# A graph network's last stage: the neighbour product on node rows, inside the pass of the last norm

## The chip, the cores and the metric

One core of a Trainium2 chip runs the whole program. The metric is the device time of one execution in microseconds, as the median of the runs. The core has five engines with instruction streams of their own: TensorE (PE; its weight loads are shown apart as PEld), VectorE (DVE), ScalarE (ACT), GpSimd (POOL) and SyncE (SP), which here only issues DMAs. They are ordered against each other by semaphores alone; within an engine, instructions run in the order of the program.

## The reference

Four graph layers, each with a layer norm and a relu ahead and a residual around it, on 10,000 nodes of 512 features and 5,000 edges. The change concerns the last:

```python
def _L3_gnn_ref(feature, src, dst, W, b):
    neigh = jax.ops.segment_sum(feature[src], dst, num_segments=n)
    degs = jax.ops.segment_sum(jnp.ones_like(dst, dtype=feature.dtype), dst, num_segments=n)
    hk_neigh = neigh / jnp.maximum(degs, 1.0)[:, None]
    hk = jnp.concatenate([feature, hk_neigh], axis=-1) @ W + b
    return jax.nn.relu(hk)
...
h = jnp.maximum(_layernorm(x, axis=-1), 0.0)
x = x + _L3_gnn_ref(h, src, dst, L3_gnn_W, L3_gnn_b)
```

W has two halves: the upper one multiplies a node's own row, the lower one the mean of its neighbours' rows. Since the product is linear, the lower half may be multiplied before or after rows are picked and summed.

## The kernel before

Nodes are worked in 79 tiles (NT) of 128 rows, edges in 40 tiles (ET) of 125. The node rows stay in SBUF in `kept` (79 x 512 per partition) from the second layer on. A DRAM tensor `table` has regions for messages per edge (MSG), and two regions for node rows (GA, GB).

Each product in 32-bit precision is a **split product**: the operand is turned (4 transposes of 128x128, `turn`, L624), ScalarE writes its rounded part (`split_z_hi`, kz_hi, L1395), DVE the rest (`split_z_lo`, kz_lo, L1390), and TensorE adds 4 x 3 matmuls of 128x512 (`dense`, L617 to L619: lo by w_hi, hi by w_lo, hi by w_hi). The weights are split the same way from `raw` (L933, L939). The **neighbour sum** gathers, with an indirect DMA issued by GpSimd (`wide_gather`, L609, a ring of three buffers rr), the source row of one edge per slot, and multiplies it with a 128x128 selection matrix (`select` on DVE, L1362; `summed` on TensorE, L1372). `mix` (L1380) adds that sum, times dinv, to kept.

The stages, one after the other: ... G1, G2, G3 (the three products of the third layer; G3 also adds the residual), G4, SE, F.

- **G3** (`gcn_*`), per tile on TensorE: turn of the next tile, split product, neighbour sum of the tile three ahead. The products, scaled, go through tb to region GA.
- **G4** (`last_norm_*`): the neighbour sum of the third layer's last product and the norm of the fourth layer. Per tile: gather, sum, mix, statistics (L1065, L1069, eps L1073), power and shift on GpSimd (rs_k L1077, nb_k L1081), then ScalarE writes relu(norm) to tb (L1802) and SP writes it to region GB.
- **SE** (`sage_edge_*`), 40 edge tiles: GpSimd gathers the source rows from GB, TensorE turns them and multiplies by the lower half of W, ScalarE copies the result from PSUM to tb (L1853), SP writes it to MSG.
- **F** (`sage_node_*`), 79 node tiles: relu(norm) anew from kept (L1889), turn, split product with the upper half of W, gather of edge rows from MSG by slot_edge, neighbour sum, then three DVE steps with the bias (b_row), the mean and the residual, and the write of the output.

The order of the work is written out by hand in the loops of each engine. The loop of SP's queue in G4 loads first the lower half of W and the bias, then issues the 79 writes, then loads the upper half of W. The third layer's stages show the form that the change takes over:

Of the kernel before, what the change touches and what calls it, by code (L numbers as in the profile page):

```python
# [19 lines left out]
def build(nc, a, out):  # L20
# [29 lines left out]
    with ExitStack() as ctx:  # L50
# [293 lines left out]
        plan_ring("SE", "kg", ET, 3)
        plan_ring("SE", "kput", ET, 2)
        for name in ("kt", "kzhi", "kzlo", "kmm", "ktb"):
            plan("SE", name, ET)
# [1446 lines left out]

        def last_norm_scalar(act):
            split_raw(act, "SE", "G3kmm", NT, raw)
            landed(act, "G3kput", NT, 2)
            for t in range(NT):
                act.wait_ge(*at("G4pow_k", 2 * t + 2))
                if t >= 2:  # L1800
                    act.wait_ge(*at_dma("G4kput", t - 2, 2))
                nc.scalar.activation(tb[:, t % 2, :], kept[:, t, :], ACT.Relu, scale=rs_k[:, t:t + 1],  # L1802
                                     bias=nb_k[:, t:t + 1]).then_inc(S("G4gh"), 1)

        def last_norm_vector(dve, is_crowded):
# [3 lines left out]
            split_lo(dve, "SE", w_hi, w_lo, raw, 0, KC)  # L1809
            for t in range(NT + 1):  # L1810
                if t < NT:
                    mix(dve, "G4", t)
                if t >= 1:
                    n, i = t - 1, (t - 1) % 2
# [15 lines left out]


        def sage_edge_sync(sp):
            for k in range(ET):
                sp.wait_ge(*at("SEktb", k + 1))
                sp.dma_start(rows_of(table, k, MSG), tb[:, k % 2, :]).then_inc(S(f"SEkput{k % 2}"), 16)

        def sage_edge_pool(pool):
            landed(pool, "G4kput", NT, 2)
            for k in range(ET):
                wide_gather(pool, "SE", k, GB + NR, src_b)  # L1840

        def sage_edge_scalar(act):
            landed(act, "G4kput", NT, 2)
            for k in range(-1, ET + 1):
                if k + 1 < ET:
                    act.wait_ge(*at("SEkt", k + 2))
# [214 lines left out]
```

## Time and profile before

| | us |
|---|---|
| median of 3 runs (4041.48 to 4042.71) | 4042.26 |
| the profiled execution | 4046.18 |
| its span, first to last instruction | 4044.5 |
| PE busy | 3721.0 (92%) |
| DVE busy | 2709.5 (67%) |
| ACT busy | 2001.1 (49%) |
| POOL busy | 1508.8 (37%) |
| granted TensorE clock, mean | 0.947 |

The profiled execution is slightly longer than the median of the runs. Busy shares are averages over stages with different limits; the page also cuts the span into 40 equal slices of 101.1 us and prints, for each, the busy tenths of the engines and the clock granted to TensorE. A clock of 1.0 is 2.4 GHz, one of 0.5 is 1.2 GHz; values in between are means over a stretch. DMA-issuing and semaphore instructions are not counted as busy.

### The profile page before, as it was taken

How to read it: one execution, taken by the hardware profiler on the slowest of the kernel's cores; microseconds unless marked ns; L12 is line 12 of the kernel's file. 1: busy time of each engine (PE TensorE's matmuls, PEld its weight loads, DVE VectorE, ACT ScalarE, POOL GpSimd, SP SyncE). 2: the span in 40 equal slices, each digit the busy share in tenths (PEclk: the TensorE clock that was granted, in tenths of full speed). 3: DMA queues.
4: the chain of work that ended last, by engine and by line, in shares of the span. 5: the costliest groups of instructions: out<-in, count | busy, mean ns of one | idle time of the engine just before them, and what ended most of it. 6: DMA issues, size and time to landing. Idle time of an engine off the chain costs nothing.

```text
span 4044.5 us, 50240 instructions
## 1 busy us (share of the span) xinstructions
PE 3721.0 (92%) x16481; PEld 2769.3 (68%) x16481; DVE 2709.5 (67%) x5366; ACT 2001.1 (49%) x3200; POOL 1508.8 (37%) x1787
## 2 busy tenths in 40 slices
PE   6899977999999989898899889999999996789999
PEld 5677765777777765686488568877767771157777
DVE  7656545999999978645844887755556665532776
ACT  4666664565565547545744667742222222223332
POOL 3443103566566546102500532222225556642222
PEclk9999988999999999999999989999999995579999
DMA  3233212222222227223222346643335554443222
GB/s 112 78 101 110 98 72 93 89 85 92 85 89 91 83 82 257 97 99 101 67 94 98 99 135 217 217 140 99 97 114 163 159 158 138 135 151 129 97 98 94
DMA packets 262774, 466.52 MB, mean 115 GB/s; under 512 B 64491, under 2 KB 64747, under 8 KB 262515
## 3 DMA queue, kind: packets, MB, share of 16 engines
q1 hardware_dynamic: 201074, 349.85, 25.6%
q0 software_dynamic: 61440, 113.43, 10.3%
q8 instruction: 137, 2.24, 0.2%
q14 instruction: 123, 1.00, 0.1%
HBM read 298.20 MB, written 248.79 MB: 135 GB/s over the span
## 4 chain that ended last, share of the span: by engine, by line
PE 76%; DVE 7%; issue 5%; ACT 4%; DMA 4%; POOL 2%; POOLq 0%; DVEq 0%; ACTq 0%; SPq 0%
PE acc L617 17%; PE acc L619 17%; PE acc L618 17%; PE yps L1372 9%; PE tps L624 7%; DMA rr<-table,slot_src 3%; PE acc L1314 2%; DVE st_all L1471 1%; DVE kept L1380 1%; POOL rr L609 1%; PE yps L624 1%; PE acc L624 1%; ACT rows L755 1%; PE acc L794 1%; PE acc L796 1%
## 5 line engine op out<-in xcount | busy, mean ns | idle before, releaser
L617 PE MATMUL acc<-w_hi,kz_lo 128*128 128x512 f32 x2056 | 840.8, 409 | 29.9 <-DVE kz_lo L1390 28.0
L619 PE MATMUL acc<-w_hi,kz_hi 128*128 128x512 f32 x2056 | 809.8, 394 | 0.0
L618 PE MATMUL acc<-w_lo,kz_hi 128*128 128x512 f32 x2056 | 805.4, 392 | 0.0
L1372 PE MATMUL yps<-rr,sel 128*128 128x512 f32 x1106 | 668.3, 691 | 131.5 <-DMA rr<-table,slot_src 110.4
L609 POOL DMA_INDIRECT rr<-table,slot_src x395 | 408.4, 1034 | 860.8 <-issue 591.9
L1395 ACT ACTIVATE kz_hi<-tps 128x512 fp32r<-128x512 f32 x356 | 213.0, 599 | 847.2 <-PE tps L624 847.1
L1380 DVE SCALAR_TENSOR_TENSOR kept<-yps,dinv,kept 128x512 f32<-128x512 f32 x474 | 355.3, 750 | 393.7 <-PE yps L1372 393.5
L617 PEld LDWEIGHTS acc<-w_hi,kz_lo 128*128 128x128 f32 x2056 | 389.5, 189 | 100.9 <-issue 27.4
L619 PEld LDWEIGHTS acc<-w_hi,kz_hi 128*128 128x128 f32 x2056 | 388.8, 189 | 87.7
L618 PEld LDWEIGHTS acc<-w_lo,kz_hi 128*128 128x128 f32 x2056 | 390.6, 190 | 72.9 <-issue 0.2
L1372 PEld LDWEIGHTS yps<-rr,sel 128*128 128x128 f32 x1106 | 202.2, 208 | 303.2 <-DMA rr<-table,slot_src 240.0
L624 PEld LDWEIGHTS tps<-ident,kept 128*128 128x128 f32 x1580 | 198.3, 141 | 211.6 <-issue 139.7
L1390 DVE TENSOR_TENSOR kz_lo<-tps,kz_hi 128x512 fp32r<-128x512 f32 x198 | 137.0, 692 | 266.5 <-ACT kz_hi L1395 266.4
L1077 POOL TENSOR_TENSOR ln_rs<-ln_mv,minus_half 128x1 f32<-128x1 f32 x237 | 131.5, 555 | 465.1 <-DVE ln_mv L1073 465.0
L1390 DVE TENSOR_TENSOR kz_lo<-kept,kz_hi 128x512 fp32r<-128x512 f32 x158 | 109.4, 692 | 226.5 <-ACT kz_hi L1395 226.5
L624 PE MATMUL tps<-ident,kept 128*128 128x128 f32 x1580 | 238.8, 274 | 1.2 <-DVE kept L1380 1.2
L1395 ACT ACTIVATE kz_hi<-kept 128x512 fp32r<-128x512 f32 x158 | 99.8, 632 | 222.7 <-PE acc L619 222.7
L1529 ACT ACTIVATE kept<-kept,bn_bias,bn_scale 128x512 f32<-128x512 f32 (+1 forms) x240 | 190.5, 799 | 24.9 <-DVE bn_bias L1510 24.9
L1362 DVE TENSOR_SCALAR sel<-iota_row,slot_node 128x128 f32<-128x128 f32 x553 | 197.8, 362 | 6.3 <-DMA table<-tb_buf 6.3
L1460 ACT ACTIVATE kept<-tps 128x512 f32<-128x512 f32 x237 | 141.6, 597 | 85.5 <-PE tps L624 79.1
L1446 ACT ACTIVATE kept<-kept,dinv 128x512 f32<-128x512 f32 x237 | 168.3, 713 | 27.9 <-DMA table<-kept 16.0
L1077 POOL TENSOR_TENSOR rs_k<-mv_k,minus_half 128x1 f32<-128x1 f32 x158 | 87.7, 555 | 251.7 <-DVE mv_k L1073 249.1
(242 smaller groups left out, 8156.8 us busy)
## 6 DMA issues: line engine op xcount, KB each, us to landing
table<-tb SPq DMA_DIRECT2D x356, 256.0 KB, 3.2
table<-kept SPq DMA_DIRECT2D x158, 256.0 KB, 2.0
x_d<-y_buf SPq DMA_DIRECT2D x79, 256.0 KB, 3.4
table<-tb_buf SPq DMA_DIRECT2D x79, 256.0 KB, 3.5
kept<-table SPq DMA_DIRECT2D x79, 256.0 KB, 4.3
rr<-x_d SPq DMA_DIRECT2D x79, 256.0 KB, 2.9
x_d<-kept SPq DMA_DIRECT2D x79, 256.0 KB, 3.2
x_in<-x_d SPq DMA_DIRECT2D x79, 256.0 KB, 2.9
```

Of the source, the lines that this page charges most:

```text
L609: return pool.indirect_dma_start(dest, None, table[:, :], bass.IndirectOffsetOnAxis(ap=col, axis=0), bounds_check=table.shape[0] - 1, oob_ ...
L617: pe.matmul(y, lo[:, cs], wh[:, w_at + c, :], start=open_ and c == 0, stop=False)
L618: pe.matmul(y, hi[:, cs], wl[:, w_at + c, :], start=False, stop=False)
L619: last = pe.matmul(y, hi[:, cs], wh[:, w_at + c, :], start=False, stop=close and c == KC - 1)
L624: last = pe.transpose(bank[:, c * P:(c + 1) * P], source[:, c * P:(c + 1) * P], ident[:, :])
L1077: pool.tensor_tensor(rs, var, minus_half[:, 0:1], ALU.pow).then_inc(S(key), 1)
L1362: dve.tensor_scalar(sel[:, t % 2, :], iota_row[:, :], slot_node[:, t:t + 1], None, ALU.is_equal)\
L1372: pe.matmul(yps[t % 2][:, :], sel[:, t % 2, :], rr5[:, t % 5, :] if agg else rr[:, t % 3, :], start=True, stop=True)\
L1380: dve.scalar_tensor_tensor(out=kept[:, t, :], in0=yps[t % 2][:, :], scalar=dinv[:, t:t + 1], in1=kept[:, t, :], op0=ALU.mult, op1=ALU.add) ...
L1390: dve.tensor_tensor(lo, source, hi.bitcast(F32), ALU.subtract).then_inc(S(p_ + "kzlo"), 1)
L1395: nc.scalar.activation(kz_hi[:, t % 2, :], source, func).then_inc(S(p_ + "kzhi"), 1)
L1529: nc.scalar.activation(r, r, ACT.Relu, scale=bn_scale[:, c:c + 1], bias=bn_bias[:, c:c + 1])\
```

## The change

The edge pass SE is gone. The split product with the lower half of W is done in the pass of G4, for every node tile: relu(norm) goes to b_row, one single buffer, which TensorE turns; kz_hi, kz_lo, the product and a copy to tb follow, and SP writes the product, in place of relu(norm), to region GB. F gathers the finished node rows by slot_src_b from there, one per edge slot, in place of edge rows by slot_edge. On TensorE four neighbour sums and a turn now stand ahead of a loop of turn, product and the sum of the tile four ahead. The bias of the last layer is loaded to b_row only after all turns and writes of G4, and the upper half of W behind the fifth write. The cut diff (plans of semaphores and the calls of the removed functions are left out):

```diff
         def last_norm_sync(sp):
             sp.wait_ge(*at("G3kow", NT))
-            sp.dma_start(raw[:, :, :], chunks(a[L3 + "W"][D:2 * D, :])).then_inc(S("SEwl"), 16)
+            sp.dma_start(raw[:, :, :], chunks(a[L3 + "W"][D:2 * D, :])).then_inc(S("G4wl"), 16)
+            for t in range(NT):
+                sp.wait_ge(*at("G4ktb", t + 1))
+                sp.dma_start(rows_of(table, t, GB), tb[:, t % 2, :]).then_inc(S(f"G4kput{t % 2}"), 16)
+                if t == 4:
+                    sp.wait_ge(*at("G4wlo", KC))
+                    sp.dma_start(raw[:, :, :], chunks(a[L3 + "W"][0:D, :])).then_inc(S("Fwl"), 16)
+            sp.wait_ge(*at("G4kt", NT))
             sp.dma_start(b_row[:, :], bcast(a[L3 + "b"])).then_inc(S("Fbrow"), 16)
-            for t in range(NT):
-                sp.wait_ge(*at("G4gh", t + 1))
-                sp.dma_start(rows_of(table, t, GB), tb[:, t % 2, :]).then_inc(S(f"G4kput{t % 2}"), 16)
-            sp.wait_ge(*at("SEwlo", KC))
-            sp.dma_start(raw[:, :, :], chunks(a[L3 + "W"][0:D, :])).then_inc(S("Fwl"), 16)
...
+        def last_norm_h(act, t):
+            act.wait_ge(*at("G4pow_k", 2 * t + 2))
+            if t >= 1:
+                act.wait_ge(*at("G4kt", t))
+            nc.scalar.activation(b_row[:, :], kept[:, t, :], ACT.Relu, scale=rs_k[:, t:t + 1],
+                                 bias=nb_k[:, t:t + 1]).then_inc(S("G4gh"), 1)
+
         def last_norm_scalar(act):
-            split_raw(act, "SE", "G3kmm", NT, raw)
+            split_raw(act, "G4", "G3kmm", NT, raw)
             landed(act, "G3kput", NT, 2)
-            for t in range(NT):
-                act.wait_ge(*at("G4pow_k", 2 * t + 2))
-                if t >= 2:
-                    act.wait_ge(*at_dma("G4kput", t - 2, 2))
-                nc.scalar.activation(tb[:, t % 2, :], kept[:, t, :], ACT.Relu, scale=rs_k[:, t:t + 1],
-                                     bias=nb_k[:, t:t + 1]).then_inc(S("G4gh"), 1)
+            last_norm_h(act, 0)
+            for t in range(-1, NT + 1):
+                if t + 1 < NT:
+                    act.wait_ge(*at("G4kt", t + 2))
+                    split_z_hi(act, "G4", t + 1, tps[(t + 1) % 2][:, :], ACT.Copy)
+                if t + 2 < NT:
+                    last_norm_h(act, t + 2)
+                if t >= 1:
+                    n = t - 1
+                    act.wait_ge(*at("G4kmm", n + 1))
+                    if n >= 2:
+                        act.wait_ge(*at_dma("G4kput", n - 2, 2))
+                    nc.scalar.activation(tb[:, n % 2, :], acc[n % 4][:, :], ACT.Copy).then_inc(S("G4ktb"), 1)
...
-            for t in range(NT + 1):
-                if t < NT:
-                    mix(dve, "G4", t)
-                if t >= 1:
-                    n, i = t - 1, (t - 1) % 2
+            for t in range(-4, NT):
+                if 0 <= t + 1 < NT:
+                    split_z_lo(dve, "G4", t + 1, tps[(t + 1) % 2][:, :])
+                n, i = t + 4, t % 2
+                if n < NT:
+                    mix(dve, "G4", n)
+                if 2 <= n + 2 < NT:
+                    select(dve, "G4", n + 2)
+                if n < NT:
+                    dve.wait_ge(*at("G4kmix", n + 1))
+                    ln_stats(dve, "G4ln_k", n, st_k[:, i, :], kept[:, n, :])
                     if n >= 2:
                         dve.wait_ge(*at("G4pow_k", 2 * n - 2))
                     ln_moments(dve, "G4ln_k", n, st_k[:, i, :], mv_k[:, i, :])
-                if t + 2 < NT:
-                    select(dve, "G4", t + 2)
-                if t >= 1:
                     ln_eps(dve, "G4ln_k", n, mv_k[:, i, 1:2])
...
+        def last_norm_turn(pe, t):
+            pe.wait_ge(*at("G4gh", t + 1))
+            if t >= 2:
+                pe.wait_ge(*at("G4kzlo", t - 1))
+            turn(pe, tps[t % 2], b_row).then_inc(S("G4kt"), 1)
 
         def last_norm_tensor(pe, is_crowded):
             spill_tensor(pe, 6, rr, sel, is_crowded)
+            for t in range(3):
+                summed(pe, "G4", t, "kmix")
+            last_norm_turn(pe, 0)
+            summed(pe, "G4", 3, "kmix")
+            pe.wait_ge(*at("G4wlo", KC))
             for t in range(NT):
-                summed(pe, "G4", t, "kmix")
-
-
-        def sage_edge_sync(sp):
...
+                if t + 1 < NT:
+                    last_norm_turn(pe, t + 1)
+                dense(pe, "G4", t, ("ktb",))
+                if t + 4 < NT:
+                    summed(pe, "G4", t + 4, "kmix")
...
         def sage_node_pool(pool, is_crowded):
-            landed(pool, "SEkput", ET, 2)
-            spill_pool(pool, 7, GA, edge_row, rr, is_crowded)
+            landed(pool, "G4kput", NT, 2)
+            spill_pool(pool, 7, GB + NR, src_b, rr, is_crowded)
             for t in range(NT):
-                wide_gather(pool, "F", t, GA, slot_edge)
+                wide_gather(pool, "F", t, GB + NR, slot_src_b)
```

## Rows read from the trace of the kernel before

**Rows 1.** The page's part on slices: granted clock of TensorE, tenths, 40 slices.

```profile
PEclk9999988999999999999999989999999995579999
```

**Rows 2.** Busy time of each engine by stretch, then granted clock and DMA.

```profile
core 0: us, PE busy (x) PEld busy (x) DVE busy (x) ACT busy (x) POOL busy (x), PEclk, DMA share, GB/s
2500.00:2700.00 200.00, 191.58 (x1012) 158.33 (x1011) 145.67 (x300) 122.98 (x193) 46.11 (x99) 0.98 0.60 196
3342.00:3348.00 6.00, 5.25 (x6) 1.79 (x6) 5.61 (x13) 1.20 (x3) 1.69 (x3) 0.57 0.13 40
3348.00:3354.00 6.00, 2.82 (x4) 0.80 (x4) 3.03 (x10) 2.36 (x3) 4.42 (x8) 0.72 0.38 123
3354.00:3568.00 214.00, 151.56 (x149) 36.70 (x148) 124.35 (x370) 60.02 (x75) 140.23 (x221) 0.52 0.41 136
3578.00:3586.00 8.00, 6.72 (x19) 5.35 (x20) 1.38 (x2) 1.19 (x2) 2.02 (x3) 0.50 0.40 118
3586.00:3711.00 125.00, 124.80 (x622) 102.76 (x620) 26.30 (x38) 42.11 (x78) 34.78 (x35) 1.00 0.48 154
3718.00:3723.00 5.00, 5.00 (x13) 3.89 (x14) 0.69 (x1) 0.78 (x2) 0.15 (x1) 0.54 0.11 34
```

**Rows 3.** Waits from 3345 to 3560 us: total, times, longest.

```profile
PEld yps L1372 <- DMA rr<-table,slot_src: 175.7, 73, 4.3
```

**Rows 4.** The chain that ended last, in stage G4: start, duration, what.

```profile
3411.67 2.09 PE yps L1372 x2
3416.41 4.21 DMA rr<-table,slot_src
```

**Rows 5.** Timeline at the seams to G3 and G4: start, duration, engine, line.

```profile
3001.11 0.39 PE L619 MATMUL acc<-w_hi,kz_hi 128*128 128x512 f32 x1
...
3015.70 0.50 PE L617 MATMUL acc<-w_hi,kz_lo 128*128 128x512 f32 x1 [0.98 <-DVE kz_lo L1387]
...
3332.81 0.39 PE L619 MATMUL acc<-w_hi,kz_hi 128*128 128x512 f32 x1
...
3342.29 5.25 PE L1372 MATMUL yps<-rr,sel 128*128 128x512 f32 x6 [9.09 <-DMA rr<-table,slot_src]
...
3345.26 0.69 DVE L1065 BATCH_NORM_STATS2 st_k<-kept 128x6 f32<-128x512 f32 x1
```

**Rows 6.** Timeline at the seam to F: last product of SE, first of F.

```profile
3710.41 0.39 PE L619 MATMUL acc<-w_hi,kz_hi 128*128 128x512 f32 x1
...
3717.74 0.80 PE L617 MATMUL acc<-w_hi,kz_lo 128*128 128x512 f32 x1 [0.53 <-DVE kz_lo L1390]
```

**Rows 7.** Timeline of TensorE over one tile of G3.

```profile
3311.74 0.60 PE L624 MATMUL tps<-ident,kept 128*128 128x128 f32 x4
...
3312.09 0.47 PE L617 MATMUL acc<-w_hi,kz_lo 128*128 128x512 f32 x1
...
3314.94 1.02 PE L1372 MATMUL yps<-rr,sel 128*128 128x512 f32 x2
...
3315.80 0.60 PE L624 MATMUL tps<-ident,kept 128*128 128x128 f32 x4
```

**Rows 8.** The page's groups of kz_hi and kz_lo: count, busy us, mean ns, idle before.

```profile
L1395 ACT ACTIVATE kz_hi<-tps 128x512 fp32r<-128x512 f32 x356 | 213.0, 599 | 847.2 <-PE tps L624 847.1
...
L1390 DVE TENSOR_TENSOR kz_lo<-tps,kz_hi 128x512 fp32r<-128x512 f32 x198 | 137.0, 692 | 266.5 <-ACT kz_hi L1395 266.4
```

**Rows 9.** Timeline of one norm in G4: eps on DVE, then the relu.

```profile
3355.35 0.14 DVE L1073 TENSOR_SCALAR mv_k<-mv_k 128x1 f32<-128x1 f32 x1
...
3356.54 0.81 ACT L1802 ACTIVATE tb<-kept,nb_k,rs_k 128x512 f32<-128x512 f32 x1 [2.46 <-POOL nb_k L1081]
```

**Rows 10.** DMA issues from 3000 us on: count, KB each, median us to landing.

```profile
table<-tb SPq DMA_DIRECT2D x199, 256.0 KB, 2.1
...
raw<-in_L_gnn_W SPq DMA_DIRECT2D x3, 1024.0 KB, 6.1
...
b_row<-in_L_gnn_b SPq DMA_DIRECT2D x2, 256.0 KB, 6.2
```

More of the change, by code:

```diff
@@ L293, in build @@
             plan(w_, "wlo", KC)
-        for w_ in ("G1", "G2", "G3", "SE", "F"):
+        for w_ in ("G1", "G2", "G3", "G4", "F"):
             plan(w_, "wl", 16)
@@ L341, in build @@
         plan_ring("G4", "kput", NT, 2)
-        for name, total in (("ln_k", NT), ("ln_ko", 2 * NT), ("pow_k", 2 * NT), ("gh", NT)):
+        for name, total in (("ln_k", NT), ("ln_ko", 2 * NT), ("pow_k", 2 * NT), ("gh", NT), ("kt", NT), ("kzhi", NT),
+                            ("kzlo", NT), ("kmm", NT), ("ktb", NT)):
             plan("G4", name, total)
[L344 to L347, printed above, removed]
         plan_ring("F", "kg", NT, 3)
@@ L1350, in wide_gather @@
             if t >= 3:
-                pool.wait_ge(*at(p_ + ("kt" if p_ == "SE" else "ks"), t - 2))
+                pool.wait_ge(*at(p_ + "ks", t - 2))
             take(pool, rr[:, t % 3, :], table[0:end, :], col[:, t:t + 1]).then_inc(S(f"{p_}kg{t % 3}"), 16)
@@ L1808, in last_norm_vector @@
             select(dve, "G4", 1)
[L1809 to L1814 removed]
+            split_lo(dve, "G4", w_hi, w_lo, raw, 0, KC)
+            for t in range(-4, NT):
[9 more added lines that the diff above has]
+                    ln_stats(dve, "G4ln_k", n, st_k[:, i, :], kept[:, n, :])
                     if n >= 2:
@@ L1826, in last_norm_tensor @@
         def last_norm_tensor(pe, is_crowded):
             spill_tensor(pe, 6, rr, sel, is_crowded)
-            for t in range(NT):
-                summed(pe, "G4", t, "kmix")
-        def sage_edge_sync(sp):
[L1833 to L1846, printed above, removed]
-                    split_z_hi(act, "SE", k + 1, tps[(k + 1) % 2][:, :], ACT.Copy)
-                if k >= 1:
-                    n = k - 1
-                    act.wait_ge(*at("SEkmm", n + 1))
-                    if n >= 2:
-                        act.wait_ge(*at_dma("SEkput", n - 2, 2))
-                    nc.scalar.activation(tb[:, n % 2, :], acc[n % 4][:, :], ACT.Copy).then_inc(S("SEktb"), 1)
@@ L1855, in sage_edge_vector @@
-        def sage_edge_vector(dve):
-            for k in range(ET):
-                split_z_lo(dve, "SE", k, tps[k % 2][:, :])
-        def sage_edge_turn(pe, k):
-            pe.wait_ge(*at_dma("SEkg", k, 3))
-            if k >= 2:
-                pe.wait_ge(*at("SEkzlo", k - 1))
-            turn(pe, tps[k % 2], rr[:, k % 3, :]).then_inc(S("SEkt"), 1)
-        def sage_edge_tensor(pe):
-            pe.wait_ge(*at("SEwlo", KC))
-            sage_edge_turn(pe, 0)
-            for k in range(ET):
-                if k + 1 < ET:
-                    sage_edge_turn(pe, k + 1)
-                dense(pe, "SE", k, ("ktb",))
+            for t in range(3):
+                summed(pe, "G4", t, "kmix")
@@ L1892, in sage_node_scalar @@
         def sage_node_scalar(act):
-            split_raw(act, "F", "SEkmm", ET, raw)
+            split_raw(act, "F", "G4kmm", NT, raw)
             act.wait_ge(*at("Fwlo", KC))
@@ L1954, in wide_sync @@
             last_norm_sync(sp)
-            sage_edge_sync(sp)
             sage_node_sync(sp)
```

7 lines of the change are left out of this document (removed).

## The prediction

> **What bounds the kernel now.** I read the clock line of the page first, then the table by stretches, then the waits and the chain inside the one stretch that stood out, and last the timeline at the seams that the change touches. The clock line shows TensorE at nine or ten tenths almost everywhere, and 5, 5 and 7 tenths in slices 34 to 36, which begin at 33 x 101.1 = 3337 us [rows 1]. That is the pass of the last norm (stage G4). The table says the same: from 3354 to 3568 us TensorE is busy for 151.6 of 214 us at a granted clock of 0.52, that is its lower level of 1.2 GHz, while DVE is busy for 124, ScalarE for 60 and GpSimd for 140 [rows 2]. What TensorE waits for there is the gather of neighbour rows, 175.7 us in 73 waits [rows 3], and the chain alternates between a gather, 4.2 us, and a neighbour sum, 2.1 us [rows 4]. The pass has one small product per tile and for the rest a loop of latencies; TensorE's dense products do not run in it at all. They come afterwards, in the edge pass (stage SE), where TensorE is busy for 124.8 of 125 us at a clock of 1.00, its upper level of 2.4 GHz [rows 2]. So two stretches lie one behind the other, of which the first is bound by latency and the second by TensorE. From the end of the last product of stage G3 (3332.81 + 0.39 = 3333.20 us) [rows 5] to the start of the first product of the last stage F (3717.74 us) [rows 6] they take 384.5 us. Everything ahead of the first mark and behind the second is bound by TensorE and keeps its instructions.
>
> **Removed.** The edge pass with 40 gathers, 40 turns, 40 split products of 12 matmuls, 40 copies and 40 writes, and with it the seam where its first gather waited until all rows of G4 were written. All of this lies on the path: 384.5 us is the whole of what is replaced.
>
> **Added to the pass of G4, per tile.** One turn (4 transposes), one split product (12 matmuls), kz_hi and kz_lo, and a copy to tb. The relu moves from tb to b_row; the write to the table is the same one. In stage G3 the same three items of TensorE (turn, product, sum) stand in one loop, and a tile takes 3315.80 - 3311.74 = 4.06 us [rows 7], with TensorE never idle. Whether the new pass holds 4.06 us depends on the others. DVE has 124.35 us in 370 instructions, five per tile, so 74 tiles and 1.68 us a tile [rows 2], to which kz_lo adds 0.69 [rows 8]: 2.4 of 4.06 us. ScalarE has 60.02 / 74 = 0.81, and kz_hi and a copy of the same shape add 0.60 each [rows 2, 8]: 2.0 us. GpSimd has 140.23 / 74 = 1.9 us and gets nothing new [rows 2]. No engine is near 4.06.
>
> **Order matters more than load.** On DVE, kz_lo of tile t+1 now stands ahead of the mix and the norm of tile t+4. The sum of t+4 is the last thing of iteration t on TensorE. After it DVE has mix, select, stats, moments and eps, 1.68 us busy and say 2.5 with the handoffs, then kz_lo of t+2, 0.7, whose turn and kz_hi end in the meantime: 3.2 us after the sum's end. The product that needs it is that of iteration t+2 and starts 0.35 us [rows 7] + 4.06 us after the sum's end. Some 1.2 us of slack. On ScalarE the relu of t+2 waits for nb_k of t+2, whose sum ended two tiles before; from a sum's end to its nb_k are the 2.5 us of DVE and GpSimd's 1.05 [rows 9], 3.6 of 8.1 us. The relu has one buffer, b_row: it waits for the turn of t+1 and is 1.4 us (kz_hi, relu) behind it, where the next turn comes 4.06 us after. A tb copy waits for the write two tiles before, and behind it on ScalarE stand the next kz_hi and relu; two tiles are 8.1 us, the copy 0.6, its issue and a landing of 2.1 [rows 10] are under 4. SP's 1 MB weight load now goes out behind write 4 and may delay one or two writes by its landing of 6.1 us [rows 10]; the 8.1 us cover that once, and without the cover it costs 1 to 2 us, once. A gather waits for the sum three tiles before: 12.2 us for issue and landing of about 5 [rows 4]. The nearest pass with norm, turn and product in one loop, stage G1, fills most of the stretch from 2500 to 2700 us: DVE is busy there for 145.67 of 200 us, more than the 60% here, and TensorE for 96% [rows 2]. So I take 4.06 us; below is not possible since the 4.06 are TensorE's own work, above I allow 0.1 us a tile, 8 us.
>
> **The sum.** (a) Start of the pass. The first sum starts at 3342.29 and its stats at 3345.26 [rows 5]; neither is moved. The stats take 0.69 us, moments and eps about 0.45 (an estimate, out of the 1.68 us that DVE has per tile), so eps ends near 3346.4; from the end of an eps to the start of the relu are 3356.54 - 3355.49 = 1.05 us [rows 9], relu 0.81: 3348.3. Turn 0 takes 0.60, kz_hi 0.60, relu 1 0.81, and the product's first matmul starts 0.35 us behind that of its turn [rows 7]: 3348.3 + 0.1 + 0.6 + 0.6 + 0.8 + 0.5 = 3350.9, thus 17.7 us after the mark. Sum 3 fits in between. Stage G3 needed only 3015.70 - (3001.11 + 0.39) = 14.2 us [rows 5]; the rest is the norm. This holds at the upper clock. At the lower one, where the edge pass and F began (clock 0.50 from 3578 to 3586, 0.54 from 3718 to 3723 [rows 2]), two turns cost up to 0.6 us each more, and the first product up to the 2.85 us that it takes [rows 7] once more: 4.0 to 4.3 us in all. F's first matmul took 0.80 us, G3's 0.50 [rows 5, 6], so G3's clock was already up. In G4 it was 0.57, then 0.72 in the first two stretches [rows 2]. I take 19.0, bounds 17.7 and 22.
> (b) From first to last product. Stage G3: 3333.20 - 3015.70 = 317.5 us [rows 5]. The new pass has one sum fewer between the two, since four instead of three precede the loop: 317.5 - 0.9 = 316.6, bounds 316 and 324.5.
> (c) Seam to F: 3717.74 - (3710.41 + 0.39) = 6.9 us today [rows 6], the weight split and the first turn.
> (d) A new wait. b_row now holds the relu, so L3's bias goes into it only behind the last write, and DVE waits for it ahead of the first kz_lo of F. Behind the last product come the copy 0.6, two issues, 6.2 us to landing of a bias row spread over 128 partitions [rows 10], kz_lo 0.7: about 8.1 us against 6.9. Queued behind this wait on DVE are both kz_lo, and TensorE waits for them. I take +1.2, bounds 0 and 2.
> New: 19.0 + 316.6 + 6.9 + 1.2 = 343.7 us, against 384.5: 40.8 us less. The gather of F now reads node rows (slot_src_b) instead of edge rows; it has 12.2 us where the node rows of G4 landed in about 4 [rows 4], so nothing. The profiled execution took 4046.18 us (span 4044.5) and would take 4005.4; it lies 3.9 us above the median of the runs, so the median goes from 4042.26 to **4001.5 us**. By the bounds it is 4042.26 - 43.9 = 3998 to 4042.26 - 29.1 = 4013.
>
> The granted clock of the stretch from 3348 to 3354 was 0.72, with a gap of TensorE in it [rows 2]. The Trainium skill ("TensorE: Matmul & The Clock Gate", section "Why this matters for your kernels") warns that idle gaps between bursts of matmuls bring the clock back to its lower level. By that rule the start of the pass, with its gaps for the relu, runs at 1.2 GHz and the median would be about 4004.5; by the start of G3, where it was up, about 4000.
>
> **Rivals.** (A) The order stretches the tile. If on DVE the kz_lo came too late by its slack of 1.2 us plus something, every product would start late. At 4.3 us a tile it costs 0.24 x 79 = 19 us: 4020 us. For it: DVE's in-order queue with waits on TensorE, GpSimd and ScalarE in one loop. Against it: G1 has the same loop at a shorter tile. (B) Slower than before: the clock. In G4 TensorE ran at 1.2 GHz for over 200 us. If it did not come up, a tile would take twice its 4.06 us (the sum alone takes 2.1 us there [rows 4]); from 10 tiles at the lower level on, 41 us, the change loses, and all 79 would give 4001.5 + 321 = 4322 us. Against it: the edge pass began at the lower level and was at 1.00 from 3586 us on [rows 2]; in the new pass TensorE has no gap to fall in. (C) The change gives nothing, because F now is bound by its gathers: they would have to take over 11 us where about 4 are seen; 79 x 0.5 us a tile would eat the gain: 4042 us.
>
> **How the numbers follow.** Forecast 0.84; A 0.10; B 0.03; C 0.02; 0.01 for anything else. The range 3997 to 4013 is that of the bounds; it leaves out A, B and C. From no change a measurement of this kernel can tell about 0.2%, 8 us. Faster by more: the forecast and A, 0.94. Within: C and a stronger A, 0.02. Slower: B and the rest, 0.04.
>
> **What would show it.** Right: clock 1.00 from some 10 us into G4 to its end, turns 4.06 us apart, TensorE without waits for kz_lo or for the gather, no wait of ScalarE for a table write, the last product of G4 near 3668 us, the first of F near 3676. (a) is wrong if the first product isn't within 3351 to 3355; (b) if the turns are more than 4.1 us apart; (d) if DVE's first kz_lo in F isn't released by the bias. What would overturn it all: a granted clock below 0.9 in the pass, or TensorE waiting for a gather in F.

## The result, and the profile after

| | before | after | forecast |
|---|---|---|---|
| median, us (4 runs each) | 4042.49 (4041.48 to 4047.54) | 4000.52 (3998.84 to 4001.76) | 4001.5 (3997 to 4013) |
| ratio, 95% interval | | 0.9893 (0.9879 to 0.9907) | |
| the profiled execution, us | 4046.18 | 3998.84 | 4005.4 |
| its span, us | 4044.5 | 3997.2 | |
| granted clock, mean | 0.947 | 0.975 | |
| PE busy, us | 3721.0 | 3749.3 | |

The kernel is 42.0 us faster, and the forecast was 1.0 us too high. TensorE does more work than before (39 more turns and products) in less time. The clock line of the page of the changed kernel, in 40 slices of 99.9 us, stands here with the line of TensorE's busy tenths above it:

```profile
PE   6899977999999998899989889999999999999999
...
PEclk9999988999999999999999989999999999999999
```

(In the rows of after every line of the code stands a few lines earlier: the turn is L621, the sum L1369, mix L1377, kz_lo L1387, kz_hi L1392, the relu L1798, the copy to tb L1816.) The stretch of 5, 5 and 7 tenths of [rows 1] is gone: no slice from the 30th on is under nine. The table of busy time by stretch (the engines, then granted clock, DMA share and GB/s) answers to [rows 2]:

```profile
core 0: us, PE busy (x) PEld busy (x) DVE busy (x) ACT busy (x) POOL busy (x), PEclk, DMA share, GB/s
3342.00:3348.00 6.00, 4.27 (x15) 2.58 (x15) 5.41 (x14) 2.71 (x4) 4.65 (x8) 0.72 0.19 49
3348.00:3354.00 6.00, 6.00 (x28) 4.60 (x27) 3.89 (x10) 2.61 (x4) 3.87 (x7) 1.00 0.17 47
3354.00:3568.00 214.00, 214.00 (x950) 159.13 (x949) 130.73 (x316) 94.32 (x159) 102.93 (x158) 1.00 0.32 103
3668.00:3675.00 7.00, 5.94 (x18) 4.76 (x19) 1.39 (x2) 3.48 (x6) 2.51 (x3) 0.53 0.19 53
3680.00:3990.00 310.00, 310.00 (x1375) 230.54 (x1374) 216.63 (x382) 97.32 (x150) 74.83 (x75) 1.00 0.29 97
```

From 3348 us on TensorE is busy all the time at 1.00, its upper level, where it was busy for 151.56 of 214 us at 0.52 before. DVE has 130.73 us in 52.7 tiles, 2.5 us a tile (forecast 2.4), ScalarE 94.32, 1.8 (forecast 2.0). The last row is stage F, with no gap either. What is waited for in the pass, from 3352 to 3660 us (total, times, longest), answers to [rows 3]:

```profile
ACT kz_hi L1392 <- PE tps L621: 173.0, 77, 2.6
POOL rr L606 <- PE yps L1369: 124.0, 70, 1.8
DVE kept L1377 <- PE yps L1369: 106.4, 74, 1.5
PEld tps L621 <- issue: 39.2, 148, 0.3
```

Before, TensorE waited for the gather; now ScalarE, GpSimd and DVE wait for TensorE, and its weight load waits for nobody else. The timeline at the seam from G3 to G4 (start, duration, engine, line, operation, and in brackets the idle time before it and its releaser), of TensorE and DVE, answers to [rows 5]:

```profile
3329.28 0.39 PE L616 MATMUL acc<-w_hi,kz_hi 128*128 128x512 f32 x1
...
3337.16 3.42 PE L1369 MATMUL yps<-rr,sel 128*128 128x512 f32 x4 [7.49 <-DMA rr<-table,slot_src]
...
3337.62 2.50 DVE L936 TENSOR_TENSOR w_lo<-raw,w_hi 128x512 fp32r<-128x512 f32 x4 [5.98 <-ACT w_hi L930]
...
3340.03 0.75 DVE L1377 SCALAR_TENSOR_TENSOR kept<-yps,dinv,kept 128x512 f32<-128x512 f32 x1
...
3340.89 0.69 DVE L1062 BATCH_NORM_STATS2 st_k<-kept 128x6 f32<-128x512 f32 x1
...
3343.97 1.11 PE L621 MATMUL tps<-ident,b_row 128*128 128x128 f32 x4 [1.73 <-ACT b_row L1798]
...
3347.11 0.48 PE L614 MATMUL acc<-w_hi,kz_lo 128*128 128x512 f32 x1
```

The first product starts 3347.11 - 3329.67 = 17.44 us behind the last of G3. One tile in the pass, answering to [rows 7]:

```profile
3354.88 0.60 PE L621 MATMUL tps<-ident,b_row 128*128 128x128 f32 x4
...
3357.01 0.68 DVE L1387 TENSOR_TENSOR kz_lo<-tps,kz_hi 128x512 fp32r<-128x512 f32 x1
...
3357.19 0.56 POOL L1074 TENSOR_TENSOR rs_k<-mv_k,minus_half 128x1 f32<-128x1 f32 x1 [0.21 <-DVE mv_k L1070]
...
3357.85 0.27 POOL L1078 TENSOR_SCALAR nb_k<-mv_k,rs_k 128x1 f32<-128x1 f32 x1
...
3358.08 1.02 PE L1369 MATMUL yps<-rr,sel 128*128 128x512 f32 x2
...
3358.94 0.60 PE L621 MATMUL tps<-ident,b_row 128*128 128x128 f32 x4
...
3359.14 0.75 DVE L1377 SCALAR_TENSOR_TENSOR kept<-yps,dinv,kept 128x512 f32<-128x512 f32 x1 [1.44 <-PE yps L1369]
```

The turns are 4.06 us apart, and DVE idles 1.44 us a tile ahead of its mix. The seam to F, answering to [rows 6]:

```profile
3663.36 0.39 PE L616 MATMUL acc<-w_hi,kz_hi 128*128 128x512 f32 x1
...
3664.79 0.43 SPq L1781 DMA_DIRECT2D b_row<-in_L_gnn_b  x1
...
3668.43 1.94 PE L621 MATMUL tps<-ident,hf_buf 128*128 128x128 f32 x8 [4.68 <-ACT hf_buf L1876]
...
3670.25 0.69 DVE L1387 TENSOR_TENSOR kz_lo<-tps,kz_hi 128x512 fp32r<-128x512 f32 x1 [2.38 <-ACT kz_hi L1392]
...
3671.00 0.79 PE L614 MATMUL acc<-w_hi,kz_lo 128*128 128x512 f32 x1 [0.63 <-DVE kz_lo L1387]
```

It takes 3671.00 - 3663.75 = 7.25 us (the last product of G4 starts at 3663.36 and takes 0.39), and the first kz_lo of F is released by kz_hi, not by the bias. The DMA issues from 3350 us on (count, KB, median us to landing) answer to [rows 10]:

```profile
rr<-table,slot_src_b POOLq DMA_INDIRECT x79, 3.2
...
b_row<-in_L_gnn_b SPq DMA_DIRECT2D x1, 256.0 KB, 3.7
```

**Where the time went.** Between the two marks 17.44 + 316.64 + 7.25 = 341.33 us stand in place of 384.54, so 43.2 us less. The profiled executions differ by 47.3 us: 3.5 us lie ahead of the first mark (3333.20 and 3329.67), where the instructions are the same, and 0.6 us behind the second. In the profiles of the eleven experiments the first mark lies anywhere from 3327.86 to 3336.36 us, so the 3.5 us are not the change's.

### The profile page after: what moved, and what is told of

It is laid out like the page before. It is cut to its first block, busy times and chain, and to the rows that moved or that the text cites. A ratio compares the mean times of both kernels' runs of the same rounds, so it can differ in the third digit from the quotient of the medians.

```text
span 3997.2 us, 51640 instructions
## 1 busy us (share of the span) xinstructions
PE 3749.3 (94%) x17105; PEld 2858.9 (72%) x17105; DVE 2749.8 (69%) x5405; ACT 2033.7 (51%) x3278; POOL 1473.4 (37%) x1747
## 4 chain that ended last, share of the span: by engine, by line
PE 81%; DVE 7%; ACT 4%; issue 4%; DMA 2%; POOL 1%; POOLq 0%; DVEq 0%; ACTq 0%; SPq 0%
PE acc L614 18%; PE acc L616 18%; PE acc L615 18%; PE yps L1369 10%; PE tps L621 7%; PE acc L1311 2%; DVE st_all L1468 1%; DMA rr<-table,slot_src 1%; DVE kept L1377 1%; PE yps L621 1%; PE acc L621 1%; POOL rr L606 1%; ACT rows L752 1%; PE acc L791 1%; PE acc L793 1%
## 5 line engine op out<-in xcount | busy, mean ns | idle before, releaser
L614 PE MATMUL acc<-w_hi,kz_lo 128*128 128x512 f32 x2212 | 903.8, 409 | 29.4 <-DVE kz_lo L1387 27.4
L616 PE MATMUL acc<-w_hi,kz_hi 128*128 128x512 f32 x2212 | 869.0, 393 | 0.0
L615 PE MATMUL acc<-w_lo,kz_hi 128*128 128x512 f32 x2212 | 863.4, 390 | 0.0
L1392 ACT ACTIVATE kz_hi<-tps 128x512 fp32r<-128x512 f32 x395 | 235.9, 598 | 928.9 <-PE tps L621 928.8
L1369 PE MATMUL yps<-rr,sel 128*128 128x512 f32 x1106 | 590.9, 618 | 65.7 <-DMA rr<-table,slot_src 46.1
L1377 DVE SCALAR_TENSOR_TENSOR kept<-yps,dinv,kept 128x512 f32<-128x512 f32 x474 | 355.0, 749 | 404.7 <-PE yps L1369 404.5
L614 PEld LDWEIGHTS acc<-w_hi,kz_lo 128*128 128x128 f32 x2212 | 417.8, 189 | 103.7 <-issue 27.4
L616 PEld LDWEIGHTS acc<-w_hi,kz_hi 128*128 128x128 f32 x2212 | 416.6, 188 | 94.0
L615 PEld LDWEIGHTS acc<-w_lo,kz_hi 128*128 128x128 f32 x2212 | 419.0, 189 | 77.3 <-issue 0.2
L621 PEld LDWEIGHTS tps<-ident,kept 128*128 128x128 f32 x1580 | 197.7, 141 | 211.3 <-issue 137.9
L1369 PEld LDWEIGHTS yps<-rr,sel 128*128 128x128 f32 x1106 | 193.2, 192 | 127.2 <-DMA rr<-table,slot_src 56.5
L1387 DVE TENSOR_TENSOR kz_lo<-tps,kz_hi 128x512 fp32r<-128x512 f32 x237 | 163.1, 688 | 158.7 <-ACT kz_hi L1392 158.6
L606 POOL DMA_INDIRECT rr<-table,slot_src_b x158 | 159.5, 1009 | 291.1 <-PE yps L1369 240.3
L1387 DVE TENSOR_TENSOR kz_lo<-kept,kz_hi 128x512 fp32r<-128x512 f32 x158 | 109.4, 693 | 224.9 <-ACT kz_hi L1392 224.9
L621 PE MATMUL tps<-ident,kept 128*128 128x128 f32 x1580 | 238.2, 274 | 1.2 <-DVE kept L1377 1.2
L1392 ACT ACTIVATE kz_hi<-kept 128x512 fp32r<-128x512 f32 x158 | 99.8, 632 | 221.1 <-PE acc L616 221.1
```

The lines of the kernel that those rows point to most:

```text
L606: return pool.indirect_dma_start(dest, None, table[:, :], bass.IndirectOffsetOnAxis(ap=col, axis=0), bounds_check=table.shape[0] - 1, oob_ ...
L614: pe.matmul(y, lo[:, cs], wh[:, w_at + c, :], start=open_ and c == 0, stop=False)
L615: pe.matmul(y, hi[:, cs], wl[:, w_at + c, :], start=False, stop=False)
L616: last = pe.matmul(y, hi[:, cs], wh[:, w_at + c, :], start=False, stop=close and c == KC - 1)
L621: last = pe.transpose(bank[:, c * P:(c + 1) * P], source[:, c * P:(c + 1) * P], ident[:, :])
L1369: pe.matmul(yps[t % 2][:, :], sel[:, t % 2, :], rr5[:, t % 5, :] if agg else rr[:, t % 3, :], start=True, stop=True)\
```

## Experiments

Each run stands beside runs of the kernel before on the same chip (4042.9 to 4044.5 us in the median). "Start" is the time from G3's last product to G4's first, "pass" from there to G4's last, "seam" from that to the first product of F: 17.44, 316.64 and 7.25 us in the changed kernel.

**1. The product on node rows, but in a pass of its own** (`e1_own_pass`). The norm pass is that of the kernel before; behind it the rows come anew from kept, and each is turned, multiplied and written. There is no edge pass and no edge gather.

```diff
+        def edge_h(act, t):
+            if t >= 2:
+                act.wait_ge(*at("SEkt", t - 1))
+            nc.scalar.activation(rr[:, t % 2, :], kept[:, t, :], ACT.Relu, scale=rs_k[:, t:t + 1],
+                                 bias=nb_k[:, t:t + 1]).then_inc(S("SEgh"), 1)
```

> The product on node rows, as in the changed kernel, but in a pass of its own behind the pass of the last norm: no edge pass, no edge gathers or writes, the neighbour product still on 79 node tiles. Theory (the gain is that the latency-bound pass of the norm covers the product): the norm pass keeps its some 230 us, then 79 tiles at 3.20 us (turn and product at 2.4 GHz) = 253 us; from G3's last product to F's first 9 + 231 + 253 + 7 = 500 us instead of 384.5, so slower than before by 116 us, near 4158 us. Rival (the gain is the dropped edge work itself, wherever the node product stands): below 4042 us.

Measured: 4148.7 us, ratio 1.0263 (1.0228 to 1.0298). Its table by stretch, the norm pass and the new one:

```profile
3345.00:3540.00 195.00, 142.83 (x142) 34.94 (x142) 118.78 (x356) 0.00 (x0) 136.44 (x215) 0.54 0.18 51
3560.00:3810.00 250.00, 250.00 (x1241) 206.32 (x1240) 53.42 (x78) 136.49 (x230) 0.00 (x0) 0.99 0.21 81
```

The norm pass is still slow at clock 0.54, and behind it stand 79 products without a gap, from 3559.03 to 3813.48 us. Working on node rows costs time by itself (39 more products); the gain comes only from placing the products where TensorE waited. It took 489.3 us between the marks instead of 500. From G3's last product to the first of the new pass it took 227.6 us, where the kernel before has 248.0 to SE's first; the gathers landed in 3.3 us with no table write beside them, where they took 3.8. That the missing writes are the reason is likely and not shown by itself.

**2. The order on DVE** (`e2_norm_before_kz`): kz_lo of the next tile behind the whole norm of the tile four ahead.

```diff
-                if 0 <= t + 1 < NT:
-                    split_z_lo(dve, "G4", t + 1, tps[(t + 1) % 2][:, :])
                 n, i = t + 4, t % 2
...
                     ln_eps(dve, "G4ln_k", n, mv_k[:, i, 1:2])
+                if 0 <= t + 1 < NT:
+                    split_z_lo(dve, "G4", t + 1, tps[(t + 1) % 2][:, :])
```

> The changed kernel with one line moved on DVE: kz_lo of tile t+1 stands behind the mix and norm of tile t+4 instead of ahead of them; every instruction and every load stays. Theory (the order of DVE decides, rival A of the prediction is one line away): the product of t+1 has to wait for the sum of t+4, then mix to eps (about 2 us) and kz_lo 0.7, and starts about 2.5 us later than today; 78 x 2.5 = 195 us more, near 4195 us, a tile 6.6 us. Rival (only the load of an engine counts, DVE has 2.4 of 4.06 us): 4000 us.

Measured: 4214.37 us, ratio 1.0426 (1.0390 to 1.0461), with no work added. The waits from 3370 to 3540 us, then TensorE's timeline:

```profile
PEld acc L614 <- DVE kz_lo L1387: 62.8, 25, 2.5
```
```profile
3442.93 0.50 PE L614 MATMUL acc<-w_hi,kz_lo 128*128 128x512 f32 x1 [2.27 <-DVE kz_lo L1387]
...
3446.68 0.60 PE L621 MATMUL tps<-ident,b_row 128*128 128x128 f32 x4
3449.55 0.80 PE L614 MATMUL acc<-w_hi,kz_lo 128*128 128x512 f32 x1 [2.27 <-DVE kz_lo L1387]
```

Each product now waits 2.27 us for kz_lo, and a tile takes 6.6 us. At 3449.55 us the matmul takes 0.80 instead of 0.50 us: after some of these gaps the clock fell for part of a product. Ten tiles of the pass took 8.1 us, and two at its start 8.2. By an estimate from these the steady part is (6.61 - 4.06) x 79 = 201 us and the twelve tiles are 18 us more; from first to last product the pass took 526.23 us for 316.64, 209.6 more, since the last tiles wait for less. So rival A's mechanism is real, and would have turned the gain into a loss; the order of the change keeps clear of it.

**3. How much slack DVE has** (`e4_two_more_stats`, `e5_three_more_stats`): two or three more statistics per tile, whose results nobody reads.

```diff
                     ln_stats(dve, "G4ln_k", n, st_k[:, i, :], kept[:, n, :])
+                    for j in range(2):
+                        dve.bn_stats(st_x[:, i, j, :], kept[:, n, :])
```

> The changed kernel with two more statistics instructions per tile on DVE (0.69 us each, 1.37 us), result unused. In the trace of after, kz_lo ends 1.6 us ahead of the product that needs it, and DVE is idle 1.4 us a tile. Theory: slack covers 1.37 us, so 4001 us, at most 4005. Rival (DVE is already on the path somewhere): 79 x 1.37 = 108 us more, 4109 us.

> The changed kernel with three more statistics instructions per tile on DVE instead of two (2.06 us), result unused. With two, a tile still took 4.06 us and DVE's idle time ahead of the mix had gone from 1.44 to 0.46 us (its kz_lo ended about 0.6 us ahead of the product). Theory: the third, 0.69 us, uses the rest up and DVE sets the pace: 0.2 to 0.5 us a tile more, 16 to 40 us, 4020 to 4045 us. That is the point at which the change would be lost. Rival (DVE's work is hidden whatever it is): 4006 us.

Measured: 4006.62 us, ratio 0.9912 (0.9877 to 0.9946), with two; 4013.28, ratio 0.9922 (0.9903 to 0.9942), with three. Between the marks that is 19.48 + 319.16 + 7.24 and 21.23 + 321.94 + 7.24 us. Timeline with two, then with three:

```profile
3444.00 0.75 DVE L1378 SCALAR_TENSOR_TENSOR kept<-yps,dinv,kept 128x512 f32<-128x512 f32 x1 [0.46 <-PE yps L1370]
...
3445.46 1.27 DVE L1836 BATCH_NORM_STATS2 st_x<-kept 128x6 f32<-128x512 f32 x2
```
```profile
3444.78 0.60 PE L622 MATMUL tps<-ident,b_row 128*128 128x128 f32 x4
...
3445.01 0.74 DVE L1378 SCALAR_TENSOR_TENSOR kept<-yps,dinv,kept 128x512 f32<-128x512 f32 x1
...
3446.47 1.86 DVE L1836 BATCH_NORM_STATS2 st_x<-kept 128x6 f32<-128x512 f32 x3
```

Two add 1.27 us, and DVE still idles 0.46 us ahead of its mix, with turns 4.06 us apart. Three add 1.86 us, DVE has no idle time left, and the turns are 4.10 apart. So the limit lies between the two, just under 1.86 us more of DVE work per tile, and not at the 1.2 that the prediction argued. The expectation for three missed: 4013.28 us lies between its theory (4020 to 4045) and its rival (4006), and a tile grew by 0.04 us, not by 0.2 or more. Statistics back to back overlap (1.86 us, not 3 x 0.69). With two the median is over the 4005 that was expected at most. Between the marks it is 4.6 us more than in the changed kernel, nearly all of it at the start: the first turn stood behind a gap of 2.85 us, took 1.12 us, and the first product then took 3357.67 - 3352.56 = 5.11 us, where it takes 3349.96 - 3347.11 = 2.85 in the changed kernel. There the clock was still at its lower level.

**4. Clock or cover** (`e3_fill_before`, `e6_five_fill_before`): the kernel before, with idle matmuls behind each neighbour sum of G4 to hold the clock up, 14 and then 5.

```diff
                 summed(pe, "G4", t, "kmix")
+                for _ in range(FILL):
+                    pe.matmul(acc[0][:, 0:P], ident[:, :], iota_row[:, :], start=True, stop=True)
```

> The kernel before, with 14 idle 128x128 matmuls behind each neighbour sum of the norm pass, whose results nobody reads. They only keep TensorE busy. Theory (part of the pass's slowness is the clock of 1.2 GHz, in the loop gather, sum, gather): the clock comes up, a sum falls from 2.07 to 0.86 us, three tiles from about 8.7 to 7.5 us, 79 x 0.4 = 32 us less, near 4010 us. Rival (latency of the gathers alone sets the pass and the sums' length is hidden): no change, 4042 us. If the clock stays down, the fillers cost 3 us a tile at 1.2 GHz and the pass grows by some 150 us.

> The kernel before with 5 idle matmuls behind each sum of the norm pass instead of 14 (14 took 3.1 us a tile at 2.4 GHz, 0.22 each, and set the pace themselves, though the clock was 1.00). Five take 1.1 us, so TensorE has 2.0 us of work a tile, less than the pass takes. Theory (the clock is part of the pass's slowness): 3 tiles in about 7.5 instead of 8.7 us, so 79 x 0.4 = 32 us less than before, near 4010 us, if the clock comes up. Rival (the gathers' latency alone): 4042 us. If the clock stays at 1.2 GHz the fillers take 2.2 us a tile and the pass grows by up to 100 us.

Measured: with 14, 4133.66 us, ratio 1.0226 (1.0182 to 1.0269); with 5, 4027.98 us, ratio 0.9962 (0.9948 to 0.9976). The stretch from 3360 to 3540 us, with 14 and with 5:

```profile
3360.00:3540.00 180.00, 180.00 (x1359) 158.49 (x1358) 75.96 (x228) 36.59 (x45) 85.97 (x135) 1.00 0.31 100
```
```profile
3360.00:3540.00 180.00, 153.33 (x822) 107.40 (x821) 114.72 (x345) 55.50 (x69) 131.85 (x207) 1.00 0.46 151
```

With 14 the experiment missed its aim: the idle matmuls took about 3.1 us a tile (0.22 us each), filled TensorE and became the bound at 4.0 us a tile. With 5 the clock is 1.00, TensorE is not full, and a tile takes 180 / 69 = 2.6 us (345 DVE instructions, five a tile) instead of 214 / 74 = 2.9 [rows 2]. From G3's last product to SE's first it took 228.3 us instead of 248.0, 20 us less; the medians differ by 16 (4027.98 and 4044.26). So of the 42 or 43 us of the change 16 to 20 can be had by the clock alone, with the edge pass in place. In the medians that is half of the 32 that was expected: TensorE still waits for gathers in this stretch (26.4 us in 67 waits). The rest needs the cover.

**5. Idle matmuls at the two seams of the changed kernel** (`e7_fill_seams`): 32 ahead of the first sum of G4, 20 ahead of the first turn of F.

```diff
+            pe.wait_ge(*at("G3kow", 76))
+            for _ in range(FILL4):
+                pe.matmul(acc[3][:, 0:P], ident[:, :], iota_row[:, :], start=True, stop=True)
             for t in range(3):
                 summed(pe, "G4", t, "kmix")
...
             spill_tensor(pe, 7, rr, sel, is_crowded)
+            for _ in range(FILLF):
+                pe.matmul(yps[0][:, 0:P], ident[:, :], iota_row[:, :], start=True, stop=True)
```

> The changed kernel with 32 idle matmuls on TensorE in the gap ahead of the first neighbour sum of the norm pass and 20 in the gap ahead of F's first turn, results unread, so that the clock doesn't fall there. Theory (the seams run at 1.2 GHz after idle time): at the start of the norm pass turn 0 takes 0.6 instead of 1.1 us, in F the first turn 0.6 instead of 1.1 and the first product 2.85 instead of 4.5 us: 2.5 to 3 us less, near 3998 us. Rival (DVE's and ScalarE's weight split, not TensorE, set the seams, and the clock comes back in time anyway): 4000.5 us.

Measured: 3998.24 us (3996.68 to 3999.78, 4 runs), ratio 0.9884 (0.9868 to 0.9900). The timeline of TensorE and DVE at the start, and the first product of F:

```profile
3339.98 2.24 PE L1370 MATMUL yps<-rr,sel 128*128 128x512 f32 x4 [0.23 <-DMA rr<-table,slot_src]
...
3340.51 2.50 DVE L937 TENSOR_TENSOR w_lo<-raw,w_hi 128x512 fp32r<-128x512 f32 x4 [5.94 <-ACT w_hi L931]
...
3342.93 0.74 DVE L1378 SCALAR_TENSOR_TENSOR kept<-yps,dinv,kept 128x512 f32<-128x512 f32 x1
...
3673.57 0.50 PE L615 MATMUL acc<-w_hi,kz_lo 128*128 128x512 f32 x1 [0.83 <-DVE kz_lo L1388]
```

At the seam to F it works: the seam takes 6.78 us, and F's first product runs at the upper level (2.90 instead of 4.51 us to the first sum). At the start nothing is gained (17.54). The first two sums end 9.62 us behind G3's last product instead of 10.91, but the mix stands behind DVE's w_lo and starts at 3342.93. Nor did the clock stay up: behind a gap of 1.80 us turn 0 took 1.12 us again, not the 0.6 that was expected. This kernel has the lowest median of all, about 2 us under the changed kernel, but the two were not run beside each other and their ranges overlap.

**6. The weight split out of DVE's way** (`e9_norm_before_w_lo`, and `e10_both` with the idle matmuls of 5 as well).

```diff
-            split_lo(dve, "G4", w_hi, w_lo, raw, 0, KC)
             for t in range(-4, NT):
...
+                if n == 1:
+                    split_lo(dve, "G4", w_hi, w_lo, raw, 0, KC)
```

> The changed kernel, but at the start of the norm pass DVE does the mix and norm of tiles 0 and 1 ahead of its four w_lo instructions (2.5 us), not behind them. In the fill experiment the first sum started 2.9 us ahead of its mix, since DVE was on w_lo. Theory (w_lo, not TensorE or its clock, sets the start of the pass): 1.5 to 2 us less from G3's last product to the first product of the norm pass, 15.5 to 16 us instead of 17.4; the rest unchanged, near 3999 us. Rival (w_lo is needed by the first product anyway and moves onto the path): 17.4 us or more.

> The norm ahead of w_lo and the idle matmuls at both seams together. Theory: the start gains its 1.5 to 2 us and, with the first sums and turns at 2.4 GHz, another 1 us; F's seam and first product gain the 2.1 us already seen (7.25 + 4.51 to 6.78 + 2.90): 5 us less than the changed kernel, near 3996 us. Rival (the fills take TensorE's time at the start once w_lo is out of the way): 3998 us.

Measured: 4007.11 us, ratio 0.9909 (0.9892 to 0.9925), and 4001.73, ratio 0.9897 (0.9881 to 0.9914); starts 18.70 and 18.12 us. The expectation, a start 1.5 to 2 us shorter, missed, and neither beats the changed kernel. The timeline of the first:

```profile
3344.00 2.49 DVE L936 TENSOR_TENSOR w_lo<-raw,w_hi 128x512 fp32r<-128x512 f32 x4
...
3344.80 0.90 POOL L1074 TENSOR_TENSOR rs_k<-mv_k,minus_half 128x1 f32<-128x1 f32 x1
...
3345.80 0.81 POOL L1078 TENSOR_SCALAR nb_k<-mv_k,rs_k 128x1 f32<-128x1 f32 x1
...
3348.33 0.68 DVE L1387 TENSOR_TENSOR kz_lo<-tps,kz_hi 128x512 fp32r<-128x512 f32 x1
...
3349.07 0.50 PE L614 MATMUL acc<-w_hi,kz_lo 128*128 128x512 f32 x1 [0.83 <-DVE kz_lo L1387]
```

The first product waits for the first kz_lo. In DVE's queue that kz_lo stands behind w_lo and the norm of tile 2, and DVE has no gap from the first mix (3340.26) to its end. DVE first idles 7.93 us until the first sum ends, and only then come the 2.5 us of w_lo; in the changed kernel w_lo runs during that wait. So the split was moved out of idle time into DVE's busy chain, which ends at the first product. The second relu also waits, 1.15 us, for GpSimd, whose two small steps run beside w_lo and take 0.90 and 0.81 us (0.56 and 0.27 in the tile of the changed kernel shown above); but the turn that follows ends before the first kz_lo does, so this wait isn't what sets the start.

**7. The bias's wait** (`e8_bias_behind_1mb`): a copy of 1 MB ahead of the bias on the same queue.

```diff
             sp.wait_ge(*at("G4kt", NT))
+            sp.dma_start(table[MSG:MSG + 4 * P, :], x[0:4 * P, :]).then_inc(sem("s_extra"), 16)
             sp.dma_start(b_row[:, :], bcast(a[L3 + "b"])).then_inc(S("Fbrow"), 16)
```

> The changed kernel with a copy of 1 MB within DRAM issued right ahead of the bias row of F. In the kernel before, the bias row was issued behind a 1 MB weight load and landed after 6.2 us; in the changed kernel it goes alone and landed after 3.7 us, and the wait (d) of the prediction cost nothing. Theory (what made it slow was the 1 MB in front of it): it lands after 6 us or more, DVE's first kz_lo of F is released by the bias instead of kz_hi, and the first product of F starts 8 us or more after G4's last instead of 7.25: about +1 us. Rival (landing times of this row just vary, or DVE's wait is behind others anyway): 3.7 us and 7.25 us.

Measured: 4004.17 us (one run); seam 3675.42 - 3666.25 = 9.17 us. The bias row's landing and the first product of F:

```profile
DMA to landing us min/median/max: 6.7/6.7/6.7
```
```profile
3674.67 1.29 DVE L1387 TENSOR_TENSOR kz_lo<-tps,kz_hi 128x512 fp32r<-128x512 f32 x2 [4.33 <-DMA b_row<-in_L_gnn_b]
3675.42 0.79 PE L614 MATMUL acc<-w_hi,kz_lo 128*128 128x512 f32 x1 [2.55 <-DVE kz_lo L1387]
```

Behind 1 MB the row lands in 6.7 us, close to the 6.2 of [rows 10], where it also stood behind 1 MB, the weight load; with only the last table write (256 KB) ahead of it, it takes 3.7. And then the chain of step (d) holds as it was written: kz_lo is released by the bias, and the seam is 1.9 us longer.

**8. The gap ahead of the first sum** (`e11_bias_at_start`): the changed kernel with one more load of the bias row behind the weight load, where the kernel before has it.

```diff
             for t in range(NT):
+                if t == 0:
+                    sp.dma_start(b_row[:, :], bcast(a[L3 + "b"])).then_inc(sem("s_extra"), 16)
```

> The changed kernel with one more load of the bias row, behind the 1 MB weight load ahead of the norm pass, where the kernel before had it. Theory (the gap ahead of the first sum was 9.1 us before and 7.5 us after because this broadcast row was in front of the gathers): the first sum starts about 9 us behind G3's last product and the first product of the pass 19 us, the 19.0 that I had forecast. Rival (gap varies by itself): 7.5 and 17.4 us.

Measured: 4002.95 us (one run), start 17.18 us. TensorE's timeline:

```profile
3341.96 5.49 PE L1369 MATMUL yps<-rr,sel 128*128 128x512 f32 x6 [8.22 <-DMA rr<-table,slot_src]
```

The first sum is 8.2 us behind the mark (G3's last product), against 7.5 in the changed kernel and 9.1 before [rows 5]. But this gap differs between profiles anyway: with the row's load there it was 7.98, 8.13 and 8.20 us in the runs `e1_own_pass`, `e3_fill_before` and `e6_five_fill_before`, and without it from 7.28 to 8.15 in eight kernels. So the 9.09 of the kernel before stands apart, and what the row itself costs isn't shown. The start of the product doesn't move with it (17.18), against the expectation of 19, as DVE's w_lo stands between the first sum and its mix anyway.

## Why the prediction was right, and where it was off

- **What bounds** was right in both halves: a stretch bound by latency (the gathers) and one bound by TensorE, one behind the other. Part 1 shows that it is their overlay that pays and not the node rows; part 4 that 16 to 20 of the 42 or 43 us can be had from the clock alone.
- **(b), first to last product**, was right: 316.64 us for 316.6, turns 4.06 us apart, TensorE without a wait. The price taken over from stage G3 held, since G3 has the same three items in one loop.
- **(a), the start, was mis-sized**: 17.44 us for 19.0, and just under its lower bound of 17.7; the first product started outside the stretch of 3351 to 3355 us that was named as its test, also by the 3.5 us of the mark. Two terms failed. "Neither is moved" was wrong: the first sum stood 7.49 us behind the mark instead of 9.09, and the first statistics 11.22 instead of 12.06; before, they waited for the first sum, and now for DVE's w_lo. Both times had been read off one profile, whose values are the latest of all thirteen: in the other kernels the first sum stood at 7.28 to 8.22 us and, where w_lo keeps its place, the first statistics at 10.84 to 11.34. With that turn 0 began 14.3 us behind the mark instead of 15.2. And of the 1.3 us that I added for a low clock 0.6 came: from turn 0 (1.11 us instead of 0.60) to the first product it took 3.14 us for 2.5; the product's first matmul took 0.48, at the upper level (0.47 in the steady pass).
- **The clock at the start** was 0.72 from 3342 to 3348 us and 1.00 from 3348 on. The third sum took 1.10 us, close to the 1.02 of the steady pass; behind the gap of 1.73 us turn 0 took 1.11 us instead of 0.60 and the fourth sum 1.92. The Trainium skill ("TensorE: Matmul & The Clock Gate", section "Why this matters for your kernels") warns that idle gaps between bursts bring the clock back to its lower level. The traces agree in part. The page's warning is for longer gaps than these, and here the clock fell behind gaps of 1.73 us and, in some tiles, of 2.27 us (part 2). But it didn't always fall: in the run `e9_norm_before_w_lo` turn 0 stood behind a gap of 1.75 us and took 0.66. The price here was 0.6 us, and the median of 4000.5 lies with the other end, a start like G3's (4000), not with the 4004.5 of a start wholly at 1.2 GHz: one sum and one turn behind this gap the clock was up. With two more statistics (part 3) it wasn't, and the first product ran at the lower level.
- **(d), the new wait, was mis-sized**: 0 for 1.2 us. The mechanism is real (part 7), but the landing of 6.2 us was taken from a place where the row stood behind 1 MB; without that it landed in 3.7. The seam is 0.3 us longer (7.25 for 6.94), with kz_hi as the releaser. The 0.3 doesn't come from the bias: in `e1_own_pass` and `e6_five_fill_before`, where the bias is loaded early as in the kernel before, the seam takes 7.24 us as well.
- The errors of (a), 1.6 us, and (d) with (c), 0.85, have the same sign: 343.7 forecast, 341.33 found. That the median came out closer than the steps, 1.0 us off, is luck. The profiled execution of the kernel before lay 3.7 us above its median and that of the changed kernel 1.7 us below, so the medians differ by 42.0 us and the profiled executions by 47.3. For the latter the forecast was 6.6 us too high (4005.4 for 3998.84), of which 3.5 lie ahead of the first mark. By the stated bounds the range began at 4042.26 - 43.9 = 3998.4 and not at 3997; the result lies inside both.
- **Rival A** didn't come: DVE's slack was argued at 1.2 us; in the tile shown above kz_lo ends 1.60 us ahead of the product that needs it, and the pass bears between 1.27 and 1.86 us of added work (part 3). It ends at 3357.69, 2.65 us behind the end of the last sum (3358.08 + 1.02 - 4.06 = 3355.04) where 3.2 were argued. That the order can be fatal was right (part 2: 6.6 us a tile). **Rival B** didn't come: from the first product on the clock was up. A clock held low all through couldn't be tried. **Rival C** didn't come: F's gathers of node rows land in 3.2 us, and F takes 326.2 us from its first product to the end, for 326.8.

**Still open:** why the gap ahead of the first sum varies (7.28 to 8.22 us, and 9.09 in the profile of the kernel before), why the clock falls behind some gaps and holds behind others as long, and why the first mark varies by 8.5 us over the profiles.

## What to carry to other kernels

If one stage waits on latencies and the next keeps TensorE full, look for work of the second that depends on single tiles of the first alone: it may even grow (79 products for 40) and still gain, as long as it stands in the gaps; in a pass of its own it loses 106 us here. Take the price of the fused loop from a stage that already has this mix of items, and take landing times from a transfer with the same queue in front of it, not from the same transfer elsewhere, and look at more than one profile before reading the length of a seam off it. What stands first in an in-order engine's queue at a seam (here the weight split) is worth as much thought as what is late: here it ran in idle time, and moved behind the first norms it held up the first product.

## What the runs showed of the hardware

- A row spread over 128 partitions (256 KB) lands 3.7 us after its issue behind a table write of 256 KB, and 5.3 to 6.7 us behind a transfer of 1 MB on the same queue (6.3 at G4's start before, 5.3 in `e1_own_pass`, 6.7 in part 7).
- GpSimd's steps on 128x1 took 0.90 and 0.81 us beside DVE's w_lo, which reads two 128x512 operands from SBUF (run of part 6), and 0.56 and 0.27 us in the changed kernel, the first of them beside kz_lo, which reads one from PSUM. The Trainium skill ("GPSIMD Engine Reference", section "1. Specifications") says that GpSimd's SBUF interfaces are shared with VectorE, with contention where a DVE instruction has two SBUF inputs; the rows agree, and in `e10_both` the two steps beside w_lo took 0.91 and 0.81 us.
- An idle matmul of 32-bit 128x128 costs 0.22 us at the upper clock. Five of them per tile held the granted clock at 1.00 in a loop where it was 0.52, and that was worth 20 us in the profiles and 16 in the medians.
- Gaps of 2.27 us between bursts of TensorE (part 2) left the clock up for most products and brought it down for part of a product in twelve tiles of 79.
